# Attention in a decoder layer: TensorE's steps inside each quad of a head in a new order

**Trace summary.** One profiled execution on the slowest core, in us unless ns is written; L12 is line 12 of the kernel. 1 busy time (PEld: TensorE's weight loads), 2 busy tenths in 40 slices (PEclk: granted clock), 3 DMA queues, 4 the chain that ended last, 5 costly groups with the idle time before them and its releaser, 6 DMA issues. The chain is left out here.

```text
span 838.9 us, 19596 instructions
## 1 busy us (share of the span) xinstructions
PE 783.6 (93%) x7434; PEld 496.9 (59%) x7435; DVE 559.2 (67%) x1072; ACT 512.3 (61%) x756; POOL 303.8 (36%) x226
## 2 busy tenths in 40 slices
PE   5899899999999999999998797889999999999994
PEld 1367344444443444444433585778888888877883
DVE  4575699999999999999980496973333333222395
ACT  4441687778887877788879487254444444343543
POOL 5040595555333355554550112132333333301121
PEclk9999799999999999999999999999999999999998
DMA  8783343334444443334232598452222222221362
GB/s 295 131 214 152 113 152 108 103 123 133 143 151 152 152 132 109 105 133 139 106 115 114 209 398 214 150 190 65 77 75 75 75 75 75 76 58 52 102 195 76
DMA packets 68362, 111.47 MB, mean 133 GB/s; under 512 B 39485, under 2 KB 49918, under 8 KB 63934
## 3 DMA queue, kind: packets, MB, share of 16 engines
q1 hardware_dynamic: 63134, 93.36, 35.7%
q0 software_dynamic: 4816, 16.65, 6.0%
q10 hardware_dynamic: 336, 0.40, 0.4%
HBM read 66.60 MB, written 32.37 MB: 118 GB/s over the span
## 5 line engine op out<-in xcount | busy, mean ns | idle before, releaser
L172 DVE TENSOR_REDUCE partial<-ring 128x1 f32<-128x512 f32 (+3 forms) x510 | 312.8, 670 | 24.2 <-PE ring L154 18.8
L709 ACT ACTIVATE probs<-scores 128x1024 f32<-128x1024 f32 (+1 forms) x320 | 270.5, 902 | 69.6 <-PE scores L747 36.9
L1284 ACT ACTIVATE hid<-turned 128x512 f32<-128x512 f32 (+1 forms) x112 | 65.6, 586 | 160.7 <-PE turned L1445 130.9
L154 PE MATMUL ring<-kstack,qstack 48*128 48x512 f16 (+1 forms) x581 | 156.4, 354 | 2.4 <-DVE partial L172 0.2
L774 PE MATMUL acc<-probs,values 128*32 128x512 f32 (+2 forms) x1472 | 156.6, 496 | 0.5 <-ACT acc_sb L714 0.3
L1470 PE MATMUL ops<-weights,work 128*128 (+1 forms) x1320 | 148.9, 273 | 2.7 <-DVE work L1685 1.4
L1445 PE MATMUL turned<-mats,weights 128*128 128x256 f16 (+1 forms) x1344 | 143.6, 262 | 3.2 <-DMA mats<-attn 2.2
L747 PE MATMUL scores<-qstack,kstack 49*128 49x512 f16 (+3 forms) x640 | 135.1, 352 | 7.2 <-ACT probs L709 5.9
L1685 DVE TENSOR_TENSOR work<-hid,work 128x512 f16<-128x512 f32 (+1 forms) x112 | 76.8, 690 | 94.9 <-ACT work L1289 94.8
L1470 PEld LDWEIGHTS ops<-weights,work 128*128 128x128 f16 x1320 | 128.4, 98 | 18.9 <-issue 3.8
L684 POOL TENSOR_TENSOR a_w_in<-a_w_in,w_scale 128x2304 f32<-128x2304 f32 x16 | 64.4, 4027 | 202.6 <-DMA a_w_in<-w_all 202.6
(11 more groups left out here) (203 smaller groups left out, 742.5 us busy)
## 6 DMA issues: line engine op xcount, KB each, us to landing
a_w_in<-w_all SPq DMA_DIRECT2D x16, 1152.0 KB, 9.1
w_split_d<-a_w_out SPq DMA_DIRECT2D x16, 1152.0 KB, 5.7
weights<-w_split_d SPq DMA_DIRECT2D x6, 2048.0 KB, 19.8
weights<-w_split_d POOLq DMA_DIRECT2D x3, 2048.0 KB, 12.1
qstack<-q_split SPq DMA_DIRECT2D x72, 64.0 KB, 2.7
kstack<-k_split SPq DMA_DIRECT2D x72, 64.0 KB, 2.8
weights<-by_token SPq DMA_DIRECT2D x8, 512.0 KB, 7.6
attn<-xT SPq DMA_DIRECT2D x4, 512.0 KB, 7.4
```

The costliest lines, as they stand in the source:

```text
L154: mm = nc.tensor.matmul(bank[:, at:at + w], qstack[rows, slot, t * P:(t + 1) * P], kstack[rows, slot, c:c + w], start=True, stop=not diagonal)
L172: return nc.vector.tensor_reduce(out=found[:, places[0]:places[-1] + 1:step], in_=bank[:, 0:WIDTH[n]].rearrange("p (k w) -> p k w", k=len( ...
L709: nc.scalar.activation(probs[:, quad % NPROBS, at:at + w], scores[half][:, first:first + w], ACT.Exp, scale=QK_SCALE).then_inc(exp_done, 1)
L1284: nc.scalar.activation(h32, hps[b].rearrange("p (j n) -> p j n", n=TW)[:, :, 0:w], ACT.Silu, scale=1.0 / WSCALE).then_inc(silu_done, 1)
```

**Timings so far.**

| | before |
|---|---|
| time, median of 3 runs | 838.39 us (837.57 to 839.48) |
| the profiled execution's own time | 840.59 us |
| its span in the profile | 838.9 us |
| mean granted TensorE clock | 0.984 of full speed |
| TensorE matmul busy | 783.6 us, 93% |
| VectorE busy | 559.2 us, 67% |
| ScalarE busy | 512.3 us, 61% |
| GpSimd busy | 303.8 us, 36% |

**Reference program.**

```python
q = (x @ wq + bq).reshape(B, S, H, Dh).transpose(0, 2, 1, 3)      # S = 2048, H = 16, Dh = 16
k = (x @ wk + bk).reshape(B, S, H, Dh).transpose(0, 2, 1, 3)
v = (x @ wv + bv).reshape(B, S, H, Dh).transpose(0, 2, 1, 3)
scores = jnp.einsum('bhqd,bhkd->bhqk', q, k) / jnp.sqrt(jnp.float32(Dh))
causal = jnp.tril(jnp.ones((S, S), dtype=bool))
scores = jnp.where(causal[None, None], scores, jnp.float32(-jnp.inf))
attn = jax.nn.softmax(scores, axis=-1)
out = jnp.einsum('bhqk,bhkd->bhqd', attn, v)
```

**Modification.**

`PLACES`, with three places for entries in a quad around a fixed order (first half, second half, weighting), is replaced by `STEPS`, one string for each quad that also holds A and B (the two halves of the scores) and W (the weighting of the quad two before). The entries, their kinds and their number in a head are the same 35 pieces, one max, one fold and one turn. The early pieces (those of quads 6 to 9, which are for the head after next) are 14 and not 15, so one piece of each head is formed a head later, and the phase ahead of the loop forms 49 pieces and not 50. The wait for a head's queries and keys stands ahead of the head's first piece.

```diff
-PLACES = (("", "wd", "w"), ("w", "w", "nw"), ("", "ww", "w"), ("d", "w", "w"), ("", "ww", "Fwp"),
-          ("", "wn", "w"), ("w", "d", "w"), ("w", "n", "w"), ("qMT", "wd", "nw"), ("", "ww", "wp"))
+STEPS = ("ABwwW", "wAdWwBdn", "AqBwwW", "wABwwWw", "nAWBwwF",
+         "wAdBwwW", "wABdnW", "wAwWnBp", "ApMTwBwWw", "ABwwWw")
+IN_PLACE = ("A", "B", "W")
...
+def steps_of(h):
+
+    def step(s, x):
+        if x in IN_PLACE:
+            return x
         kind, ahead = OTHERS[x] if x in OTHERS else ("piece", 2 if s in EARLY_QUADS else 1)
         return (kind, h + ahead, 0 if x in OTHERS else x)
 
-    return [[[y for y in (entry(s, x) for x in place) if 0 <= y[1] < H] for place in places] for s, places in enumerate(DEALT)]
+    return [[y for y in (step(s, x) for x in steps) if y in IN_PLACE or 0 <= y[1] < H] for s, steps in enumerate(DEALT)]
...
                     if kind == "piece":
+                        if e == FIRST_PIECE[g]:
+                            pe.wait_ge(stack_in[g % NSTACK], (g // NSTACK + 1) * STACK_DMAS)
                         group = given.index(min(given))
...
             for h in range(H):
-                pe.wait_ge(max_in, h * MAX_DMAS + MAX_DMAS)
                 for s in range(NQUAD):
-                    ahead = h + (2 if s in EARLY_QUADS else 1)
-                    if ahead < H and s in (0, EARLY_QUADS[0]):
-                        pe.wait_ge(stack_in[ahead % NSTACK], (ahead // NSTACK + 1) * STACK_DMAS)
-                    for half in range(2):
-                        scores_half(h, s, half)
-                        given[:] = [w for _, _, w in halves_of(s)[half]]
-                        through_ring(RING[h][s][half])
-                    if h * NQUAD + s >= LAG:
-                        weigh(*divmod(h * NQUAD + s - LAG, NQUAD))
-                    through_ring(RING[h][s][2])
+                    for x in STEPS_OF[h][s]:
+                        if x not in IN_PLACE:
+                            through_ring([x])
+                        elif x == "W":
+                            if h * NQUAD + s >= LAG:
+                                weigh(*divmod(h * NQUAD + s - LAG, NQUAD))
+                        else:
+                            half = "AB".index(x)
+                            if (s, half) == (0, 0):
+                                pe.wait_ge(max_in, h * MAX_DMAS + MAX_DMAS)
+                            scores_half(h, s, half)
+                            given[:] = [w for _, _, w in halves_of(s)[half]]
```

More of the change, by code:

```diff
@@ L87 @@
 EARLY_QUADS = tuple(range(6, NQUAD))
-PLACES = (("", "wd", "w"), ("w", "w", "nw"), ("", "ww", "w"), ("d", "w", "w"), ("", "ww", "Fwp"),
-          ("", "wn", "w"), ("w", "d", "w"), ("w", "n", "w"), ("qMT", "wd", "nw"), ("", "ww", "wp"))
+STEPS = ("ABwwW", "wAdWwBdn", "AqBwwW", "wABwwWw", "nAWBwwF",
+         "wAdBwwW", "wABdnW", "wAwWnBp", "ApMTwBwWw", "ABwwWw")
+IN_PLACE = ("A", "B", "W")
 OTHERS = {"M": ("max", 1), "F": ("fold", -1), "T": ("turn", -1)}
-(FOLD_AT,) = [s for s, places in enumerate(PLACES) if "F" in "".join(places)]
+(FOLD_AT,) = [s for s, steps in enumerate(STEPS) if "F" in steps]
 def kind_of(n):
@@ L108, in deal_pieces @@
         left.setdefault(kind_of(n), []).append(n)
-    dealt = [[[x if x in OTHERS else left[x].pop(0) for x in place] for place in places] for places in PLACES]
+    dealt = [[x if x in OTHERS or x in IN_PLACE else left[x].pop(0) for x in steps] for steps in STEPS]
     assert not any(left.values())
@@ L114 @@
 DEALT = deal_pieces()
-EARLY_PIECES = [x for s in EARLY_QUADS for place in DEALT[s] for x in place if x not in OTHERS]
-def ring_of(h):
-    def entry(s, x):
+EARLY_PIECES = [x for s in EARLY_QUADS for x in DEALT[s] if x not in OTHERS and x not in IN_PLACE]
+def steps_of(h):
+    def step(s, x):
+        if x in IN_PLACE:
+            return x
         kind, ahead = OTHERS[x] if x in OTHERS else ("piece", 2 if s in EARLY_QUADS else 1)
         return (kind, h + ahead, 0 if x in OTHERS else x)
-    return [[[y for y in (entry(s, x) for x in place) if 0 <= y[1] < H] for place in places] for s, places in enumerate(DEALT)]
-RING = [ring_of(h) for h in range(H)]
+    return [[y for y in (step(s, x) for x in steps) if y in IN_PLACE or 0 <= y[1] < H] for s, steps in enumerate(DEALT)]
+STEPS_OF = [steps_of(h) for h in range(H)]
 RING_END = [("fold", H - 1, 0), ("turn", H - 1, 0)]
-ENTRIES = [x for quads in RING for places in quads for place in places for x in place] + RING_END
+ENTRIES = [x for quads in STEPS_OF for steps in quads for x in steps if x not in IN_PLACE] + RING_END
 ENTRY_AT = {x: e for e, x in enumerate(ENTRIES)}
@@ L133 @@
 LAST_PIECE = {g: e for e, (kind, g, _) in enumerate(ENTRIES) if kind == "piece"}
+FIRST_PIECE = {g: e for e, (kind, g, _) in reversed([*enumerate(ENTRIES)]) if kind == "piece"}
 VFIRST = NT - 5
@@ L195, in pieces_behind @@
     if kind == "m":
-        return 2 if n % 4 == 3 else 0
+        behind = len(FIRST_PIECES) - FIRST_BEHIND_OTHERS
+        return 2 if n % 4 == 3 and n // 4 < behind // 2 else behind % 2 if n == DC * CT - 1 else 0
     return 2 * {"qk": n >= NQ * 4 - 2, "v": n % 2, "t": n % 3 != 2}[kind]
+FIRST_BEHIND_OTHERS = sum(pieces_behind(kind, n) for kind, count in (("qk", 4 * NQ), ("v", NT), ("t", CT)) for n in range(count))
 def decoder_layer(nc, x, xT, ctx_n, ctxT, wq, wk, wv, wo, b_qk, bv, bo, lm, w_all, gT, out):
```

**After the run.** The edit saved 0.77% of the run time.

| | before | after |
|---|---|---|
| time, median of 7 runs | 838.39 us (835.94 to 839.63) | 831.75 us (830.66 to 833.74) |
| ratio, with 95% interval | | 0.9923 (0.9905 to 0.9940) |
| span in the profile | 838.9 us | 831.4 us |
| TensorE matmul / VectorE / ScalarE busy | 783.6 / 559.2 / 512.3 us | 777.3 / 559.0 / 516.8 us |
| the loop starts at | 88.0 us | 87.9 us |

What follows compares the result with a forecast made beforehand. VectorE was taken to bound the attention loop, its idle time being what could be won. 838.4 us less 8.5 us won in about 13 heads plus 0.6 us for a moved piece gave 830.5 us, within 826.5 to 837.0 us.

Steps and rivals of the forecast that it cites:

- VectorE sets the pace, TensorE's busy share is no limit: In the attention loop VectorE is busy 47.25 of 50 us; TensorE, showing 49.30 us, mostly waits for a ring bank.
- The block of weighting and fold goes, and the 0.57 us of idle with it: In quad 4 the 1.54 us block becomes the fold alone, about 1 us, behind two pieces with 1.24 us of reductions.
- A W B without a piece may bring back 0.1 to 0.2 us: In quad 4, A, W and B run without a piece between them, which may bring back 0.1 to 0.2 us of idle.
- 0.65 us won in a head, over about 13 heads: Of VectorE's 0.91 us idle in a head of 23.75 us, 0.65 us is won, over about 13 heads 8.5 us.
- ceiling: Winning all of VectorE's 0.91 us idle in each of 13 heads would give 826.5 us.
- One piece moves into the loop, 0.6 us: One piece moves from the phase ahead into the loop, a cost of 0.6 us.
- The first head does not give much: The loop's first head is not held by VectorE, so it gives little of the gain.
- The feared way to a slower time: B behind W in quads 1, 4, 7 delays ScalarE's exponentials; VectorE stalls 0.5 us at each, about 850 us.

**Why the prediction was right, and where it was not.**

The forecast was 830.5 us, within 826.5 to 837.0; measured were 831.75 us, against 838.39 before, ratio 0.9923 (0.9905 to 0.9940). The main cause of the gain is less idle time of VectorE between pieces: in twelve steady heads, from turn to turn, it is busy 268.9 us before and 268.7 after, while the heads take 284.99 and 278.88 us. This is 6.1 of the 7.5 us between the profiles. The largest part hangs on quad 4, where the weighting (W) now stands between the two halves of the scores (A and B) and no longer in one block with the fold: with that alone undone the twelve heads take 3.8 us more.

- "VectorE sets the pace, TensorE's busy share is no limit" held. In eight kernels with the same work in other orders, VectorE was busy 267.7 to 269.2 us in twelve heads (271.3 in one), and the heads followed its idle time, 9.2 us at 278.0 us and 18.2 us at 286.9.
- "The block of weighting and fold goes, and the 0.57 us of idle with it" held: that idle is gone from every head, and with the block alone put back the kernel took 835.77 us, with 0.68 us of idle at that place. But the step took the block for the whole reason. In the kernel before, B waits 0.47 us for ScalarE just ahead of the block and holds up the pieces behind it; such waits ahead of scores came to 13.0 us in the twelve heads, and the changed kernel's list has none. With the block put back one came back in each head, 0.34 us, 4.1 us in all. With W between A and B, ScalarE has the length of a weighting before TensorE needs it. No run parts the block from this wait.
- The step also took it as a gain of quad 4 alone, and there it failed. With quad 4 alone split in the kernel before, an idle of 0.74 us stood at A, W, B, behind a wait of W for ScalarE of 0.42 us, and the twelve heads took 1.4 us more. One more piece ahead made that 1.2 us less than before, although W waited as long. The split pays because the new quad 3 and quad 4 put two pieces between the weighting of quad 3 and A, W, B, and still have two in front of the fold.
- "A W B without a piece may bring back 0.1 to 0.2 us": 0.32 us, in every head.
- "0.65 us won in a head, over about 13 heads" was the mis-sized term, and two misses in it partly cancel, which is luck. The gain was 0.51 us in twelve heads. Three of the twelve have no idle at their start and take 22.99, 22.89 and 22.86 us, 0.84 us less than the 23.75 before on the mean: more than 0.65. The forecast counted 0.91 us of idle in a head, but the same head's length less VectorE's busy time is 1.34 us, since gaps too short for the timeline add to it; so the "ceiling" of 826.5 us was none.
- What took the difference back is a wait that the kernel before did not have. The new order has two pieces fewer between the transpose of the maxima and the next head's first scores (six and not eight), a head is also faster, and the DMA of the maxima, 1.7 to 3.4 us to landing, now ends last in many heads: 3.5 us in eight waits at the weight loads, up to 0.6 us. The mean of the twelve heads is 23.24 us, 0.33 us above those three, or 3.9 us in twelve. With the maxima transposed two pieces earlier the wait vanished and all heads took 23.17 us, 0.07 us less; the same move cost 0.16 us a head in the kernel before, where there was no such wait. If the place costs the same in both, the wait cost 0.23 us a head, 2.8 us in twelve. An edit that takes the wait away at no other cost was not found, so 2.8 to 3.9 us is an estimate.
- "One piece moves into the loop, 0.6 us": no such cost shows. The piece falls in the last head with pieces, where VectorE then idles until the maxima come, 3.00 us before and 3.39 us after. The end of the loop took 50.7 us before and 50.4 after, but these stretches are not alike: by `PLACES` and `STEPS` the turn that opens it stands two pieces later, so the changed kernel has one piece fewer there and two more ahead of the first turn.
- "The first head does not give much" held: from the start of the loop to the first turn 45.9 and 45.1 us, in spite of the two more pieces. There the clock differs: the granted 0.59 and 0.56 of full speed from 90 to 102 us before are about 10 us at the half level (1.2 of 2.4 GHz), 0.60 and 0.83 after about 7 us.
- The feared way to a slower time, the weighting waiting for ScalarE where B stands behind W (about 850 us), did not come in the changed kernel, whose list has no such wait. It is real all the same: it was 0.42 us a head with quad 4 alone split in the kernel before. With `max` and `turn` between the halves of quad 7 of the changed kernel ScalarE idled 1.15 us for the second half and TensorE waited for its exponentials; that kernel took 839.82 us, the whole gain lost. VectorE's idle time explains 3.4 of the 6.1 us that its twelve heads took more; the rest stays open.

How the 2.35 us that the twelve heads gain without the split is shared among the other nine quads was not tried.

**What to carry to other kernels.**

Where one engine feeds a saturated one in program order through a short ring, an idle time of the saturated engine belongs to the stretch without entries that lies ahead of it, and can be moved as easily as removed: count the entries that stand in the ring when each long step begins, for the whole cycle, and not only around the worst step, and count the feeding engine's waits for others as part of the step. A reordering also changes the distances between a producer and its consumer on other paths (here a DMA of about 2 us, and ScalarE's exponentials); read for each such pair how much slack the trace shows before it is shortened. Judge such edits by the steady cycles in the trace as well as by the time: the twelve heads before all take 23.74 or 23.75 us, while the stretch ahead of them went from 45.9 to 51.2 us in another kernel with its clock. Whether a cycle's length repeats from one execution to the next, no run here shows, as each kernel has one profile.

**What the runs showed of the hardware.**

- The granted clock fell at the start of the loop in every kernel, behind a short stop of TensorE between the phase ahead and the loop (1.06 us of idle at 87.9 us and 1.07 us at 89.9 us in the changed kernel), and how long it stayed low differed: 0.59 and 0.56 from 90 to 102 us before, 0.60 and 0.83 after, and 0.68, 0.50, 0.50 and 0.61 from 90 to 114 us with quad 4 alone split. With that last one the stretch to the first turn took 5.2 us longer than before, with the same instructions but for the order in quad 4, nearly as much as the change won in twelve steady heads (6.1 us). None of these stretches was below 0.50. The Trainium skill, page "TensorE: Matmul & The Clock Gate", Part 1, says that the gate passes either half or all of the pulses; these means between 0.50 and 1.00 agree with a mix of the two levels.
- A reduction of 128x512 from PSUM lasts 0.69 us alone, but two in a row take 1.29 us. So an idle time that parts two of them would cost about 0.09 us more than its length. This is an estimate, and two heads of the changed kernel do not bear it out: one with two more idle times, 0.62 us in all, is 0.60 us longer.
- The two DMAs of the maxima, the same in each head, took 1.7 to 3.4 us to landing before and after, and 1.6 to 2.1 us with the maxima transposed two pieces earlier in the changed kernel; what sets the spread stays open. A wait that has no slack against such a spread comes in some heads and not in others.
